# Attention and quantised feed-forward on 8 cores: silu from Tanh and a VectorE product, scales from the maximum alone, bn_stats for one row tile, y read from PSUM

## The edit

- silu: ScalarE computes Tanh of half the first product instead of Silu, and VectorE makes (tanh + 1) times the product from PSUM; the factor of one half goes into the scale of the Gelu that follows. The dummy activations that fetched the Silu tables become one for Gelu.
- The scale that quantises y and h comes from the largest absolute value alone. The root is still computed, and used later for what scales the products back.
- Layer norm of row tile 1: mean and variance by bn_stats and bn_aggr on VectorE instead of the gelu sums and two Square passes on ScalarE.
- y is read from PSUM by VectorE and by ScalarE's squares; the copy to SBUF is gone, and the two tiles use different banks.
- The order of VectorE's and ScalarE's work after attention is rewritten; VectorE's clips 2 and 3 of the second weight stand behind row tile 1's scale.

```diff
@@ -56,6 +56,7 @@
 NEG = -1e30
 EPS = 1e-5
 ROUND = 1.5 * 2.0 ** 23
+LEAST = 1e-5 * EPS ** 0.5
 
 
 MEAN_SLOT = 1
@@ -96,7 +97,6 @@
         o_sums = sb("o_sums", [P, GROUPS, T])
         o_inv = sb("o_inv", [P, GROUPS, TT, GH])
         y_turned_back = sb("y_turned_back", [P, TT, P])
-        y = sb("y", [P, T])
         y_t = sb("y_t", [P, UB, TT, P], BF16)
         ident_b, ident = sb("ident_b", [P, P], BF16), sb("ident", [P, P])
         zeros = sb("zeros", [P, T], BF16)
@@ -112,6 +112,7 @@
         inv_left = sb("inv_left", [P, UB])
         inv_rows = sb("inv_rows", [NPROD, UB, P], BF16)
         ystat, hstat = sb("ystat", [P, UB, 9]), sb("hstat", [P, UB, 18])
+        ln_part, ln_mv = sb("ln_part", [P, FC, 6]), sb("ln_mv", [P, 2])
 
 
         early = probs[:, GH:2 * GH].rearrange("p a b c -> p (a b c)")
@@ -161,7 +162,7 @@
         pv_bank = [pv, pv, pv, misc]
         f1_bank = [[sm[:, 1], st[:, 0], st[:, 1], pv[:]], [st[:, 2], st[:, 3], st[:, 0], st[:, 1]]]
         o_turn = sm[:, 0].rearrange("p (k i d e) -> p k i d e", k=TT, i=GH, d=DH)
-        y_rows = y_quant_turn = sm[:, 1]
+        y_rows, y_quant_turn = [sm[:, 1], sm[:, 0]], [sm[:, 1], sm[:, 1]]
         inv_turn = [bank[0:NPROD, 0:P // 2].bitcast(BF16) for bank in (pv, sm[:, 0])]
         prod = [pv, misc]
 
...
@@ -203,6 +204,13 @@
 
             if value > 0:
                 eng.wait_ge(s, value)
+
+        def f1_tile(t, chunks):
+
+            if len(chunks) == 1:
+                return f1_bank[t][chunks[0]]
+            first = 2 - chunks[0]
+            return st[:, first:first + 2].rearrange("p a b -> p (a b)")
 
         def halves_of_chunk(n):
             return slice(WCOLS // 2 * (n % 2), WCOLS // 2 * (n % 2 + 1))
@@ -385,17 +393,19 @@
                 def make_y(t):
 
                     pe.wait_ge(o_divided, 2 * t + 2)
-                    if t:
+                    for k in range(TT):
+                        mm = pe.transpose(y_rows[t][:, P * k:P * (k + 1)], y_turned_back[:, k], ident[:])
+                    mm.then_inc(y_made, 1)
+
+                def turn_y(t):
+
+                    pe.wait_ge(y_q, t + 1)
+                    if t == 0:
+                        pe.wait_ge(y_sq, 1)
+                    else:
                         pe.wait_ge(silu_done, 1)
                     for k in range(TT):
-                        mm = pe.transpose(y_rows[:, P * k:P * (k + 1)], y_turned_back[:, k], ident[:])
-                    mm.then_inc(y_made, 1)
-
-                def turn_y(t):
-
-                    pe.wait_ge(y_q, t + 1)
-                    for k in range(TT):
-                        mm = pe.transpose(y_quant_turn[:, P * k:P * (k + 1)], y_quant[:, P * k:P * (k + 1)], ident[:])
+                        mm = pe.transpose(y_quant_turn[t][:, P * k:P * (k + 1)], y_quant[:, P * k:P * (k + 1)], ident[:])
                     mm.then_inc(y_turned, 1)
 
                 def turn_inv(t):
@@ -404,7 +414,7 @@
                     if t == 0:
                         pe.wait_ge(o_evac, GROUPS - 1)
                     else:
-                        pe.wait_ge(o_divided, GROUPS)
+                        pe.wait_ge(y_sq, 2)
                     pe.transpose(inv_turn[t], inv_stack[:, t], ident_b[:]).then_inc(inv_turned, 1)
 
                 def idle(bank, count):
@@ -687,36 +697,31 @@
                                       o_inv[:, g].rearrange("p k (i d) -> p k i d", d=1).broadcast_to([P, TT, GH, DH]),
                                       ALU.mult).then_inc(o_divided, 1)
 
-                def largest(o):
-
-                    dve.wait_ge(y_ready, o + 1)
-                    dve.tensor_reduce(ystat[:, o, 1:2], y[:], AX, ALU.max, apply_absolute_value=True).then_inc(y_max, 1)
+                def quantise_y(o):
+
+                    s = ystat[:, o]
+                    dve.wait_ge(y_made, o + 1)
+                    then(dve.tensor_reduce(s[:, 1:2], y_rows[o], AX, ALU.max, apply_absolute_value=True))
+                    then(dve.tensor_scalar(s[:, 4:5], s[:, 1:2], 1.0 / 127.0, LEAST / 127.0, ALU.mult, ALU.max))
+                    then(dve.reciprocal(s[:, 6:7], s[:, 4:5]))
+                    ge(dve, y_turned, o)
+                    dve.tensor_scalar(y_quant, y_rows[o], s[:, 6:7], ROUND, ALU.mult, ALU.add).then_inc(y_q, 1)
+
+                def y_variance(o):
+
                     dve.wait_ge(y_sq, o + 1)
                     dve.tensor_scalar(ystat[:, o, 2:3], ystat[:, o, 0:1], 1.0 / T, EPS, ALU.mult, ALU.add).then_inc(y_var, 1)
 
-                def scales(s, rms, done, handed=False):
-
-                    dve.wait_ge(rms, done)
+                def worth(s, mean, halved):
+
+                    return dve.tensor_scalar(s[:, 7:8], s[:, 4:5], (0.5 if halved else 1.0) / 127.0, mean, ALU.mult, ALU.mult)
+
+                def worth_y(o):
+
+                    s = ystat[:, o]
+                    dve.wait_ge(y_rms, o + 1)
                     then(dve.tensor_scalar(s[:, 4:5], s[:, 1:2], s[:, 3:4], 1e-5, ALU.mult, ALU.max))
                     then(dve.reciprocal(s[:, 5:6], s[:, 4:5]))
-                    last = dve.tensor_scalar(s[:, 6:7], s[:, 5:6], 127.0, s[:, 3:4], ALU.mult, ALU.mult)
-                    if handed:
-                        last.then_inc(h_scale_ready, 1)
-                    else:
-                        then(last)
-
-                def worth(s, mean):
-
-                    then(dve.tensor_scalar(s[:, 7:8], s[:, 4:5], 1.0 / 127.0, mean, ALU.mult, ALU.mult))
-
-                def quantise_y(o):
-
-                    s = ystat[:, o]
-                    dve.wait_ge(y_max, o + 1)
-                    scales(s, y_rms, o + 1)
-                    ge(dve, y_turned, o)
-                    dve.tensor_scalar(y_quant, y[:], s[:, 6:7], ROUND, ALU.mult, ALU.add).then_inc(y_q, 1)
-
                     stack, left = inv_stack[:, o], inv_left[:, o:o + 1]
                     dve.tensor_scalar(s[:, 8:9], s[:, 5:6], 127.0, wstat[:, 0, 2:3], ALU.mult, ALU.mult)
                     then(dve.tensor_scalar(stack[:, 0:3], s[:, 5:6].to_broadcast([P, 3]), 127.0, wstat[:, 0, 2:3],
@@ -724,12 +729,12 @@
                     then(dve.tensor_tensor(left, s[:, 8:9], stack[:, 0:1], ALU.subtract))
                     then(dve.tensor_copy(stack[:, 4:6], left.to_broadcast([P, 2])))
                     dve.tensor_tensor(stack[:, 3:4], left, stack[:, 4:5], ALU.subtract).then_inc(inv_ready, 1)
-                    worth(s, wstat[:, 0, 1:2])
+                    then(worth(s, wstat[:, 0, 1:2], True))
 
                 def y_turn_evac(o):
 
                     dve.wait_ge(y_turned, o + 1)
-                    dve.tensor_scalar(y_t[:, o].rearrange("p a b -> p (a b)"), y_quant_turn, -ROUND, None, ALU.add).then_inc(y_back, 1)
+                    dve.tensor_scalar(y_t[:, o].rearrange("p a b -> p (a b)"), y_quant_turn[o], -ROUND, None, ALU.add).then_inc(y_back, 1)
 
                 def inv_evac(o):
 
@@ -756,22 +761,41 @@
                         abs_sum(4)
                         abs_sum(5)
                     if slot == 14:
-                        largest(0)
+                        quantise_y(0)
                         abs_sum(6)
-                        quantise_y(0)
+                y_variance(0)
                 divide(2)
+                worth_y(0)
                 inv_evac(0)
                 abs_sum(7)
 
 
                 def halves(c):
                     return slice(F // 2 * c, F // 2 * (c + 1))
+
+                def silu_product(t, *chunks):
+
+                    dve.wait_ge(tanh_done, FC * t + chunks[-1] + 1)
+                    cols = slice(512 * chunks[0], 512 * (chunks[-1] + 1))
+                    dve.scalar_tensor_tensor(out=h_pre[t][:, cols], in0=h_pre[t][:, cols], scalar=1.0, in1=f1_tile(t, chunks),
+                                             op0=ALU.add, op1=ALU.mult).then_inc(silu_done, len(chunks))
 
                 def mean_h(t):
 
                     s = hstat[:, t]
                     dve.wait_ge(gelu_done, 2 * t + 2)
                     dve.tensor_scalar(s[:, 9:10], s[:, 16:17], s[:, 17:18], -1.0 / F, ALU.add, ALU.mult).then_inc(ln_mean, 1)
+
+                def statistics(t):
+
+                    s = hstat[:, t]
+                    for c in range(FC):
+                        dve.wait_ge(gelu_done, 2 * t + c // 2 + 1)
+                        last = dve.bn_stats(ln_part[:, c], h[t][:, 512 * c:512 * (c + 1)])
+                    then(last)
+                    then(dve.bn_aggr(ln_mv[:], ln_part[:].rearrange("p a b -> p (a b)")))
+                    dve.tensor_scalar(s[:, 10:11], ln_mv[:, 1:2], EPS, None, ALU.add).then_inc(ln_var, 1)
+                    dve.tensor_scalar(s[:, 9:10], ln_mv[:, 0:1], -1.0, None, ALU.mult).then_inc(ln_mean, 1)
 
                 def centre(t, c):
 
@@ -794,12 +818,22 @@
                     dve.tensor_reduce(hstat[:, t, 1:2], h[t], AX, ALU.max, apply_absolute_value=True).then_inc(h_max, 1)
 
                 def scale_h(t):
+                    s = hstat[:, t]
```

(109 more changed lines are left out.)

## What the kernel has to compute

```python
def rms_norm(x):
    return x * jax.lax.rsqrt(jnp.mean(x * x, axis=-1, keepdims=True) + EPS)
def act_quant(x):
    scale = 127.0 / jnp.clip(jnp.max(jnp.abs(x), axis=-1, keepdims=True), 1e-05)
    q = jnp.clip(jnp.round(x * scale), -128.0, 127.0) / scale
    return x + jax.lax.stop_gradient(q - x)
def weight_quant(w):
    scale = 1.0 / jnp.clip(jnp.mean(jnp.abs(w)), 1e-05)
    q = jnp.clip(jnp.round(w * scale), -1.0, 1.0) / scale
    return w + jax.lax.stop_gradient(q - w)
def bitlinear158(x, w, b):
    return jnp.einsum('bsd,od->bso', act_quant(rms_norm(x)), weight_quant(w)) + b
...
h = jax.nn.silu(bitlinear158(y, w1, b1))      # y: (256, 512) an item, w1: 2048 x 512
h = jax.nn.gelu(h, approximate=False)
h = layer_norm(h, ln_g, ln_b)                 # over the 2048 columns
out = x + bitlinear158(h, w2, b2)
```

## Where the time went without the edit

| | before |
|---|---|
| device time, median of 3 runs | 144.29 us (143.21 to 151.42) |
| profiled execution: its own time / span | 143.85 us / 142.0 us |
| spans of the 8 cores | 136.5 to 142.0 us |
| busy, whole span: TensorE, VectorE, ScalarE, GpSimd | 109.9, 101.1, 95.1, 67.7 us |
| busy from 95 to 142 us (47 us): the same | 34.27, 34.52, 32.05, 26.56 us |
| granted TensorE clock, 105 to 110 / 115 to 120 / 120 to 125 us | 0.66 / 0.55 / 0.77 |
| granted TensorE clock, 125 to 142 us | 1.00 |

### Profiler output for the unedited kernel

One profiled execution on the slowest core, in us unless ns is written; L12 is line 12 of the kernel. 1 busy time (PEld: TensorE's weight loads), 2 busy tenths in 40 slices (PEclk: granted clock), 3 DMA queues, 4 the chain that ended last, 5 costly groups with the idle time before them and its releaser, 6 DMA issues.

```text
span 142.0 us, 1953 instructions; the slowest of 8 cores (136.5 to 142.0 us)
## 1 busy us (share of the span) xinstructions
PE 109.9 (77%) x613; PEld 42.6 (30%) x623; DVE 101.1 (71%) x183; ACT 95.1 (67%) x131; POOL 67.7 (48%) x136
## 2 busy tenths in 40 slices
PE   6563796048889749999999999999749809688890
PEld 2130651002133212233323334545222203234450
DVE  5556713049899936789698947984699799789912
ACT  3000568505759958679999998966869499779630
POOL 8970642402232553367853280100999974697000
PEclk9999999755799996999999999999986975799999
DMA  4999999498385659991000000096000000000011
GB/s 142 152 167 223 296 216 193 140 287 305 114 297 160 165 67 233 247 374 66 5 1 1 1 6 1 12 323 268 0 2 0 0 0 0 0 5 0 0 74 74
DMA packets 8509, 16.39 MB, mean 115 GB/s; under 512 B 1284, under 2 KB 4756, under 8 KB 7732
## 3 DMA queue, kind: packets, MB, share of 16 engines
q1 hardware_dynamic: 7972, 15.49, 38.5%
q0 software_dynamic: 240, 0.66, 2.2%
q10 hardware_dynamic: 288, 0.13, 1.3%
HBM read 12.46 MB, written 0.52 MB: 91 GB/s over the span
## 4 chain that ended last, share of the span: by engine, by line
PE 45%; DVE 19%; DMA 16%; SPq 5%; POOL 5%; ACT 4%; issue 3%; DVEq 0%; POOLq 0%; ACTq 0%
PE sm L322 10%; DVE negmax L631 9%; PE st L335 8%; DMA mb<-mask 8%; PE pv L351 7%; DMA k_rows<-probs 6%; PE st L517 4%; SPq L220 3%; DMA q_rows<-max_row 3%; PE misc L351 3%; PE misc L544 2%; DVE probs L788 2%; PE st L413 2%; PE sm L382 2%; DVE hstat L794 2%
## 5 line engine op out<-in xcount | busy, mean ns | idle before, releaser
L631 DVE TENSOR_REDUCE negmax<-sm 128x1 f32<-128x512 f32 x64 | 41.9, 685 | 14.1 <-PE sm L322 13.2
L894 ACT ACTIVATE probs<-st 128x1024 f32<-128x1024 f32 x32 | 32.4, 1023 | 8.4 <-PE st L335 7.9
L322 PE MATMUL sm<-k_rows,q_rows 128*128 128x512 bf16 x58 | 24.6, 429 | 9.2 <-DMA k_rows<-probs 6.1
L1064 POOL TENSOR_SCALAR raw<-raw,wstat 128x512 f32<-128x512 f32 x32 | 24.3, 774 | 8.1 <-DVE wstat L650 8.1
L335 PE MATMUL st<-q_rows,k_rows 128*128 128x512 bf16 x63 | 19.6, 392 | 2.5 <-DMA q_rows<-max_row 1.8
L874 ACT ACTIVATE spare<-raw 128x1024 bf16<-128x1024 f32 x11 | 11.5, 1048 | 9.6 <-DMA raw<-w 9.5
L413 PE MATMUL sm<-zeros 128*128 128x512 bf16 x37 | 13.9, 534 | 4.9 <-ACT probs L959 3.7
L1047 POOL CAST max_parts<-negmax 128x4 bf16<-128x4 f32 x16 | 3.0, 186 | 29.3 <-DVE negmax L631 29.3
L351 PE MATMUL pv<-probs,vone 128*32 128x256 f32 x192 | 15.2, 399 | 0.3 <-ACT probs L894 0.3
L322 PEld LDWEIGHTS sm<-k_rows,q_rows 128*128 128x128 bf16 x64 | 6.4, 101 | 28.2 <-DVE negmax L631 16.7
L885 ACT ACTIVATE raw<-raw,minus_round 128x1024 bf16<-128x1024 f32 x10 | 11.4, 1143 | 0.0
(11 more groups left out here) (157 smaller groups left out, 191.2 us busy)
## 6 DMA issues: line engine op xcount, KB each, us to landing
raw<-w SPq DMA_DIRECT2D x8, 1024.0 KB, 8.4
k_rows<-probs SPq DMA_DIRECT2D x11, 128.0 KB, 2.7
q_rows<-probs SPq DMA_DIRECT2D x8, 128.0 KB, 2.6
q_rows<-ln_g SPq DMA_DIRECT2D x1, 1024.0 KB, 5.5
k_rows<-ln_b SPq DMA_DIRECT2D x1, 1024.0 KB, 7.3
xs<-x SPq DMA_DIRECT2D x1, 512.0 KB, 3.6
q_rows<-probs POOLq DMA_DIRECT2D x4, 128.0 KB, 7.7
out<-raw SPq DMA_DIRECT2D x2, 256.0 KB, 2.0
```

Source lines behind the costliest of these rows:

```text
L322: pe.matmul(sm[:, i % 2], q_rows[:, o, hl, P * i:P * (i + 1)], k_rows[:, o, hl], start=True, stop=True).then_inc(sm_ready, 1)
L631: dve.tensor_reduce(negmax[:, head % 2, i:i + 1], sm[:, i % 2], AX, ALU.max, negate=True).then_inc(sm_read, 1)
L894: act.activation(probs[:, head % (2 * GH), 2 * half:2 * half + 2], st[:, 2 * half:2 * half + 2], ACT.Exp).then_inc(exp_done, 1)
L1064: pool.tensor_scalar(piece(i, n, p), piece(i, n, p), wstat[:, i, 2:3], ROUND, ALU.mult, ALU.add).then_inc(w_scaled[i], 1)
```

## On the chip

Run time went up by 10.4%.

| | before | changed |
|---|---|---|
| device time, median | 147.85 us (143.21 to 151.96, 4 runs) | 160.94 us (157.73 to 164.15, 4 runs) |
| profiled execution: its own time / span | 143.85 / 142.0 us | 157.73 / 155.9 us |
| spans of the 8 cores | 136.5 to 142.0 us | 148.4 to 155.9 us |
| busy: TensorE, VectorE, ScalarE, GpSimd | 109.9, 101.1, 95.1, 67.7 us | 115.9, 106.8, 88.2, 62.8 us |

The changed kernel takes 1.104 times as long (95% interval 1.069 to 1.139). The three runs of the kernel before that stand further up are among its four here. The two medians also hold executions in which one die ran slower; the ratio leaves them out.

What follows compares the result with a forecast made beforehand. The prediction took VectorE as the fullest engine, busy 34.5 us of the last 47 us, with the chain of waits ending through it. It added 5 us in the middle and about 6 in the tail: 155 us, range 148 to 160.

Steps and rivals of the forecast that it cites:

- 5 us lost up to VectorE's last reduction of h: Loss forecast in the middle, from VectorE's added work and the waits of both tiles' squares: 5 us.
- about 6 us behind it: Growth forecast for the tail, from VectorE's last reduction to the end: about 6 us, where 10.8 us followed before.
- the two clips, 1.1 us each: VectorE's second-weight clips after the last reduction, some 1.1 us each; the second holds back three of four first-row-tile products.
- the matmuls that follow, with the store: End of the tail, after the clips: forecast to need 12 to 14 us, among them the last 1.74 us.
- The products: Six silu products added to VectorE, four at about 0.75 us and two at about 1.3 us: 5.6 us.
- bn_stats with its combination: Statistics over 2048 columns added to VectorE: at least 2.3 us, nearer 2.8 us with the combination.
- VectorE's some 6 us of idle time: VectorE's idle time before its last reduction, some 6 us, set against the added work.
- charged 2.8 us, called the least: VectorE's added work, beside its idle time, moves its end from 131.2 to 134 us at the least.
- 136 to 138 us: Forecast moment at which VectorE's last reduction ends, after the added work and both waits of the squares.
- the clip ahead of ScalarE's squares: ScalarE's squares stand behind a clip waiting for VectorE's second clip, holding the root for the shift another 1 to 2 us.
- The first tile's squares: After attention they wait for VectorE's quantised y, so the turned sums and first product come about 2 us later.
- The three table loads of 1.28 us saved: Three of ScalarE's four late table loads, 1.28 us each, removed; counted as almost all ScalarE's time.

## Looking back

### Why the prediction was right in direction and too low

The forecast was slower, 155 us (148 to 160), from 5 us lost up to VectorE's last reduction of h and about 6 us behind it. The kernel came out 1.104 times as long as before (1.069 to 1.139), about 14 us, with a profiled execution of 157.73 us and a median of 160.94 us, 0.9 us above the range; its four executions took 157.73, 159.72, 162.16 and 164.15 us. The direction and each place of loss were right; the size was short by 3 us. All stretches below are medians of the eight cores of one execution.

**The main cause is the place of two clips of the second weight on VectorE.** A clip brings half a chunk of that weight to its last values. The two used to stand ahead of the second row tile's shift and now stand behind that tile's largest value. Three of four steps of the first tile's second product wait for them, so these could no longer run beside VectorE's work. The stretch from VectorE's last reduction of h to the end (the tail) was 10.9 us before and 18.4 us changed. Moving only these two clips in the kernel before made it 18.9 us and the kernel 1.043 times as long; putting only them back in the changed kernel made it 11.8 us, and 1.057 times instead of 1.104. It also made the stretch ahead of the reduction 1.2 us longer, so by the stretches the clips' place is 5.4 of the 14.0 us, as much as all new work on VectorE (silu products and statistics). Taken back after it, one by one, ScalarE's order gave 1.5 us, the silu products 3.3, the statistics 2.1; 1.9 us are ahead of the first product, and the rest gains 0.2.

**The tail was undersized, and this is the step that failed.** The forecast added about 6 us; 7.5 were measured. It counted the two clips, 1.1 us each, and put the matmuls that follow, with the store, at 12 to 14 us. That alone gives 3.4 to 5.4 us more than the 10.8 before; the scale and the quantisation between the clips, 2 us, stand in no term. And it put at nothing that TensorE would be granted a lower clock behind its wait for the clip. The held product began 4.2 us after the reduction on every core, and from there to the end 13.7 to 14.8 us went by; on the slowest core 14.5 us. There the engine had waited 4.22 us for the clip, and was then granted 0.50 (1.2 GHz) from 141 to 145 us:

```profile
136.62 0.60 PE L540 MATMUL st<-ident,probs 128*128 128x128 f32 x4
141.45 1.89 PE L554 MATMUL pv<-raw,probs 128*128 128x512 bf16 x4 [4.22 <-DVE raw L676]
143.13 0.63 PE L423 MATMUL sm<-zeros 128*128 128x512 bf16 x1
143.55 1.06 PE L540 MATMUL st<-ident,probs 128*128 128x128 f32 x4
144.41 1.91 PE L554 MATMUL pv<-raw,probs 128*128 128x512 bf16 x4
...
147.30 1.03 PE L554 MATMUL pv<-raw,probs 128*128 128x512 bf16 x4
```

Four matmuls of the same shape took 1.89 us there and 1.03 us from 147.3 us on. With 14 matmuls of zeros in the wait, each such four took 1.03 to 1.04 us, the held product still began 4.2 us after the reduction, the rest took 12.1 us on every core, and the tail 16.2 us:

```profile
138.29 3.19 PE L423 MATMUL sm<-zeros 128*128 128x512 bf16 x14
142.57 1.04 PE L554 MATMUL pv<-raw,probs 128*128 128x512 bf16 x4 [1.10 <-DVE raw L678]
```

So 2.2 of the tail's 7.5 us are the clock (1.7 to 2.7 by core), and 5.3 us the order; 1.2 us of that are ScalarE's, as the tail went from 11.8 to 10.6 us when its order was put back behind the clips'. The Trainium skill's page TensorE: Matmul & The Clock Gate, section Wait — 56ns, not 53.3ns?, gives 426.7 ns from start to start for 512 columns at the low clock and 215.7 ns at the high one, a difference of 211 ns. These rows come near it, (1.91 - 1.03) / 4 being 220 ns.

**VectorE was the fullest engine, and work added to it cost time: right in kind, too small in size.** The products were forecast at 5.6 us busy and measured at 5.2; bn_stats with its combination at 2.8 and measured at 2.7. The forecast let VectorE's some 6 us of idle time take in most of that and charged 2.8 us, called the least. Taken back in turn, with all order as before, the silu products gave back 3.3 us of the 42.0 us between first product and last reduction, and the statistics 2.1 us, after which this stretch took 36.6 us against 36.5. So the new work cost 5.4 us, and only 2.5 us of it went into waits.

**The time up to the last reduction was summed too low.** The forecast put the reduction at 136 to 138 us, and the slowest core had its end at 137.3 us, where the core that the forecast was read from had 131.2. But the sum then used 5 us. By the medians of the cores it is 1.9 us ahead of the first product and 4.6 us behind it, 6.5 us. That the forecast's own moment was met is in part luck: the new work cost 2.6 us more than it was charged, the clip ahead of ScalarE's squares less than its 1 to 2 us, and moving the two clips out gave back 1.2 us that the forecast did not count.

**The first tile's squares cost 1.9 us, as forecast (about 2).** They wait for the quantised y, and the copy of the group sums stands behind them on ScalarE: it starts 5.02 us after the turn of y, 3.27 us before. This is read from the timelines; no run put the squares alone back. The 1.9 us are about all that is left, 1.011 times before (1.005 to 1.017), when silu, statistics and order are taken back.

**The clip ahead of ScalarE's squares was worth 0.3 us where it was tested, not 1 to 2.** With ScalarE's order put back, after the clips, the time to the last reduction went only from 42.3 to 42.0 us: GpSimd's quantisation then ran beside other work of VectorE and slowed that instead. In the changed kernel VectorE did wait 1.63 us for the root ahead of its shift. But it also waited 2.18 us for it in the kernel before with nothing but the two clips moved, so such a wait opens when the clips leave that place. What ScalarE's order alone adds to it in the changed kernel, no run shows.

**The three table loads of 1.28 us saved brought nothing that can be seen.** ScalarE spent time waiting for VectorE, 4.97 us ahead of one clip, and no run takes the loads apart from the products:

```profile
124.56 1.15 ACT L926 ACTIVATE raw<-raw,minus_round 128x1024 bf16<-128x1024 f32 x1 [4.97 <-DVE spare L676]
```

The Trainium skill's page ScalarE: Activation LUTs, section What ACT_TABLE_LOAD costs, puts a switch of tables at about 2.66 us, of which about 1.38 us are a drain. The trace of the kernel before has the 1.28 us, but no such gap: the activation in front ended at 114.35 us, a load began at 114.37 us and the Gelu behind it at 115.67 us. Here a load costs 1.3 us, and the measurement decides.

### What to carry to other kernels

Ask of each item in an engine's fixed order who waits for it: two clips of 1.1 us each, moved behind VectorE's longest chain, held another engine's products and cost some 6 us with no work added. When a change opens a wait on TensorE like the 4.2 us here, look at the clock granted behind it: here it cost 2.2 us, and matmuls of zeros in the wait gave them back. And work moved from an engine with slack to the engine that sets the end is paid for, less what falls into its waits (3.3 of 5.2 us here for the silu products), although ScalarE was spared 7 us of work.

### What the runs showed of the hardware beyond that

Some small instructions suffer from a neighbour. On VectorE a subtraction of 128x1 (line 729) took 0.16 us with GpSimd quiet, and 0.61 us while GpSimd scaled the second weight, in the same execution of the changed kernel:

```profile
93.88 0.16 DVE L729 TENSOR_TENSOR inv_left<-ystat,inv_stack 128x1 f32<-128x1 f32 x1
...
103.23 7.29 POOL L1090 TENSOR_SCALAR raw<-raw,wstat 128x512 f32<-128x512 f32 x10
...
105.32 0.61 DVE L729 TENSOR_TENSOR inv_left<-ystat,inv_stack 128x1 f32<-128x1 f32 x1
```

The TENSOR_SCALAR of 128x1 ahead of it (line 726), with one tensor input, took 0.21 us in both places. It goes both ways: GpSimd's power of 128x1 for the first tile's root took 1.39 us at 129.0 us, beside VectorE's centring, and for the second tile's 0.55 us at 143.0 us with VectorE idle. The Trainium skill's GPSIMD Engine Reference, section Specifications, says that GpSimd's SBUF interfaces are shared with VectorE, with contention where VectorE's instruction runs in a 2-port performance mode or has two SBUF inputs. The subtraction and the centring have two SBUF inputs, and the rows agree.
